# Four changes in a fused attention and expert kernel: the order of early score products, a bias add split by batch, row scaling on ScalarE, and some bank copies on VectorE

### What is the reference?

```python
# layer 0
scores = where(valid, (Q @ K.T) / 16, -1e9); y = softmax(scores) @ V        # x += tanh(g) * y
logits = h @ w_router.T; top = argmax(logits); score = sigmoid(max(logits))  # rows scaled by score
out = shared(h) + sum_e expert_e(score * h for the tokens of e)
# layer 1
q, k, v = h @ wq.T, ctx @ wk.T, ctx @ wv.T                 # 16 heads of 16
att = softmax(q @ k.T / 4) @ v
x = x + tanh(g) * (att @ wo.T + bo)                        # bo: the output bias
q, k, v = rope(h @ Wq), rope(h @ Wk_c @ Wk), h @ Wv_c @ Wv # self-attention, low-rank keys and values
x2 = h + softmax(q @ k.T / 4) @ v @ Wo
```

### What does the change do?

Four edits. (1) The cross attention's score products 0 and 1 are issued between the last pieces of keys and values, and the wait for three of those pieces' copies moves behind the quads' first score products; the output bias is added batch by batch inside the loop over quads instead of in one instruction ahead of it; and the queries of batch 1 are loaded before the second half of its keys. (2) Layer 0's scores of batch 2 are issued after the first batch's transposes. (3) The rows of batches 4 to 7 are scaled by ScalarE, after its first SiLU, instead of by VectorE. (4) In self-attention, nine copies out of bank 6, those that follow an even quad, are made by VectorE instead of ScalarE.

```diff
+SCORES_AFTER = {len(EARLY) - 3: [0], len(EARLY) - 2: [1]}
...
+def vector_copies(n):
+    return [p for p in bank6_self(n) if n % 2 == 0 and p[0] in "tCKQV"]
...
             load_k(1, 0)
-            load_k(1, 1)
             sp.wait_ge(s("c_qst0"), 128)
             load_q(1)
+            load_k(1, 1)
...
             for b in range(NB):
-                pool.wait_ge(s("b_xs"), b + 1)
+                if b < NB // 2:
+                    pool.wait_ge(s("b_xs"), b + 1)
+                else:
+                    pool.wait_ge(s("b_sig"), b - NB // 2 + 2)
...
                 nc.scalar.activation(sil[:, u % 2, 0:HALF], PB[GU_BANKS[u % 3][0]][:, 0:HALF], ACT.Silu).then_inc(s("b_sil"), 1)
+                if u == 0:
+                    act.wait_ge(s("b_sig"), 1)
+                    for b in range(NB // 2, NB):
+                        nc.scalar.activation(xs[:, b, 0:D], hN[:, b, :], ACT.Copy, scale=r1[:, 1, b:b + 1]) \
+                            .then_inc(s("b_sig"), 1)
...
             for n in range(4 * NB):
                 b, g = n // 4, n % 4
                 for w, c, i in bank6_self(n - 1):
-                    bank6_copy(w, c, i)
+                    if (w, c, i) not in vector_copies(n - 1):
+                        bank6_copy(w, c, i)
...
             nc.vector.tensor_copy(slot[:], r1[:, 7, :]).then_inc(s("b_slot"), 1)
-            for b in range(NB // 2, NB):
-                scaled_rows(b)
...
             link(nc.vector.tensor_scalar(grow[:], brow["bo"][0:T], tg[0:T, 1:2], None, ALU.mult))
-            link(nc.vector.tensor_tensor(x[:], x[:], grow[:].unsqueeze(1).to_broadcast([T, NB, D]), ALU.add))
+
+            def add_output_bias(b):
+                link(nc.vector.tensor_tensor(x[:, b, :], x[:, b, :], grow[:], ALU.add))
...
+                if g == 2:
+                    add_output_bias(b)
                 if b >= 1 and g == 1:
                     c_normalise(b - 1)
...
+            def vector_copy(w, b, i):
...
+                if w == "t":
+                    dve.wait_ge(s("c_turn"), 2 * b + 2)
+                    dve.wait_ge(s("c_y"), b - 1)
+                    nc.vector.tensor_copy(att_t[:, b % 2], bank3(6, KT, T)).then_inc(s("c_attT"), 1)
+                elif w == "Q":
+                    dve.wait_ge(s("qry"), 2 * KT + KT * b + i + 1)
+                    nc.vector.tensor_scalar(qT[:, i, cut], PB[6][:, 0:wide], float(DH) ** -0.5, None, ALU.mult).then_inc(s("qry_sb"), 1)
...
             for n in range(4 * NB):
                 b, g = n // 4, n % 4
+                for w, c, i in vector_copies(n - 1):
+                    vector_copy(w, c, i)
...
             first_scores(1)
             queries(2)
-            first_scores(2)
             constants(1)
...
-                if 3 <= i < NB:
+                if i < NB:
                     first_scores(i)
...
-            pe.wait_ge(s("c_vones"), 2)
-            for piece in EARLY[-len(KV_BANKS):]:
-                pe.wait_ge(s(read_out(piece)[0]), read_out(piece)[1])
-            pe.wait_ge(s("q_low"), 2 * KT)
...
                     early(n)
+                    for m in SCORES_AFTER.get(n, ()):
+                        scores(m)
                     n += 1
...
+            pe.wait_ge(s("c_vones"), 2)
+            pe.wait_ge(s("q_low"), 2 * KT)
+            early_read(len(EARLY) - 3)
...
-            for n in range(4 * AHEAD):
+            for n in range(2, 4 * AHEAD):
                 scores(n)
+            for m in (len(EARLY) - 4, len(EARLY) - 2, len(EARLY) - 1):
+                early_read(m)
```

More of the change, by code:

```diff
@@ L779, in _ @@
             pool.wait_ge(s("n_hN"), NB * (turn("e") + 1))
-            pool.wait_ge(s("b_xs"), NB + 1)
+            pool.wait_ge(s("b_xs"), NB // 2 + 1)
             pool.wait_ge(s("b_slot"), 3)
@@ L1486, in d_residual @@
                 nc.vector.tensor_tensor(hN[:, b, :], PB[6][0:T, 0:D], hN[:, b, :], ALU.add).then_inc(s("d_x2"), 1)
+            def vector_copy(w, b, i):
+                if w in "QCK":
+                    cut = slice(T * UNITS[b][0], T * UNITS[b][1])
+                    wide = cut.stop - cut.start
+                if w == "t":
[5 more added lines that the diff above has]
+                    nc.vector.tensor_scalar(qT[:, i, cut], PB[6][:, 0:wide], float(DH) ** -0.5, None, ALU.mult).then_inc(s("qry_sb"), 1)
+                elif w == "C":
+                    dve.wait_ge(s("c_qst1"), 64)
+                    dve.wait_ge(s("d_kvc"), b + 1)
+                    nc.vector.tensor_copy(kvcT[:, cut], PB[6][:, 0:wide]).then_inc(s("d_kvcsb"), 1)
+                elif w == "K":
+                    dve.wait_ge(s("d_k"), KT * b + i + 1)
+                    nc.vector.tensor_copy(krT[:, i, cut], PB[6][:, 0:wide]).then_inc(s("d_ksb"), 1)
+                elif w == "V":
+                    dve.wait_ge(s("d_v"), b + 1)
+                    if b < VBUF:
+                        dve.wait_ge(s("c_av"), NG * (b + NB - VBUF + 1))
+                    else:
+                        dve.wait_ge(s("d_av"), NG * (b - VBUF + 1))
+                    nc.vector.tensor_copy(vpad[0:T, b % VBUF, 0, :].rearrange("p (h c) -> p h c", c=32)[:, :, 0:DH],
+                                          PB[6][0:T, 0:D].rearrange("p (h c) -> p h c", c=DH)).then_inc(s("d_vsb"), 1)
             for n in range(4 * NB):
                 b, g = n // 4, n % 4
+                for w, c, i in vector_copies(n - 1):
+                    vector_copy(w, c, i)
                 if n == 4:
@@ L2019, in scores, with early_read @@
                    True, True).then_inc(s("c_s"), 1)
+            n = len(FIRST)
+            for half in range(3):
+                for _ in BEFORE[half][n if half == 0 else 0:]:
+                    if half and EARLY[n] == BEFORE[half][BETWEEN]:
+                        c_queries(half - 1)
+                    if EARLY[n] == KS[BACK[1][0]][0]:
+                        pe.wait_ge(s("ld_ctx1"), 48)
+                    early(n)
+                    for m in SCORES_AFTER.get(n, ()):
+                        scores(m)
+                    n += 1
+                if half < 2:
+                    ln_pe("c", range(NB // 4 * half, NB // 4 * (half + 1)))
+            def early_read(n):
+                pe.wait_ge(s(read_out(EARLY[n])[0]), read_out(EARLY[n])[1])
+            pe.wait_ge(s("c_vones"), 2)
+            pe.wait_ge(s("q_low"), 2 * KT)
+            early_read(len(EARLY) - 3)
             def self_scores(n):
```

### Where does the old version spend its time?

One profiled execution on the slowest core, in us unless ns is written; L12 is line 12 of the kernel. 1 busy time (PEld: TensorE's weight loads), 2 busy tenths in 40 slices (PEclk: granted clock), 3 DMA queues, 4 the chain that ended last, 5 costly groups with the idle time before them and its releaser, 6 DMA issues.

```text
span 510.5 us, 9060 instructions
## 1 busy us (share of the span) xinstructions
PE 477.6 (94%) x3274; PEld 322.0 (63%) x3274; DVE 263.6 (52%) x656; ACT 193.4 (38%) x483; POOL 146.6 (29%) x177
## 2 busy tenths in 40 slices
PE   8999898999999989999999998799899899999991
PEld 7477654445557668888888876677667574444440
DVE  4746552122134686566669886786642226124351
ACT  2333131111113445555565666889841122100000
POOL 2320114010117125423336333330010775002142
PEclk9999889999999989999999999999998999999997
DMA  7999904579974686974623544368440254011100
GB/s 243 418 316 417 401 32 117 185 301 381 406 272 132 207 251 197 278 242 153 202 93 123 163 133 118 131 195 288 148 191 0 79 163 121 1 56 37 30 17 20
DMA packets 33829, 92.61 MB, mean 181 GB/s; under 512 B 7949, under 2 KB 19149, under 8 KB 30584
## 3 DMA queue, kind: packets, MB, share of 16 engines
q1 hardware_dynamic: 27576, 79.82, 45.4%
q0 software_dynamic: 5776, 12.13, 7.7%
q10 hardware_dynamic: 432, 0.07, 0.1%
HBM read 73.91 MB, written 18.43 MB: 181 GB/s over the span
## 4 chain that ended last, share of the span: by engine, by line
PE 77%; DVE 10%; issue 4%; ACT 3%; DMA 2%; POOL 2%; POOLq 0%; SPq 0%; DVEq 0%; ACTq 0%
PE pb L1634 71%; DVE nmx L1440 1%; POOL xs_dram L679 1%; DVE prob L1447 1%; PE pb L1849 1%; DVE nmx L1384 1%; DMA hN<-yt_dram 1%; PE pb L1644 1%; DVE hN L1158 1%; DVE x L1327 1%; PE pb L1958 1%; PE pb L1813 1%; PE pb L2091 1%; DMA xs_dram<-arena,slot 1%; DVE ctxbuf L1400 1%
## 5 line engine op out<-in xcount | busy, mean ns | idle before, releaser
L1634 PE MATMUL pb<-split 128*100 128x362 f32 (+3 forms) x352 | 84.5, 323 | 2.5 <-DVE nmx L1384 1.6
L1634 PE MATMUL pb<-ring,big 128*116 (+1 forms) x232 | 76.8, 578 | 0.0
L1384 DVE TENSOR_REDUCE nmx<-pb 100x1 f32<-100x361 f32 x128 | 62.2, 526 | 24.1 <-PE pb L1634 22.6
L1634 PEld LDWEIGHTS pb<-split 128*100 128x100 f32 (+2 forms) x352 | 59.8, 179 | 10.9 <-DVE nmx L1384 4.4
L1634 PEld LDWEIGHTS pb<-ring,big 128*116 128x116 f32 (+1 forms) x232 | 31.2, 162 | 42.0 <-issue 40.9
L1022 ACT ACTIVATE big<-pb 121x400 f32<-121x400 f32 (+1 forms) x96 | 48.2, 505 | 18.7 <-PE pb L1634 16.0
L740 POOL TENSOR_TENSOR shift<-consts,nmx 100x400 fp32r<-100x400 f32 x32 | 28.3, 885 | 70.5 <-DVE nmx L1384 67.3
L1634 PE MATMUL pb<-hT,wgu 128*128 128x400 f32 (+1 forms) x112 | 36.4, 464 | 3.2 <-ACT tT L955 1.3
L1634 PE MATMUL pb<-shift 100*121 100x400 f32 (+1 forms) x96 | 34.7, 361 | 0.0
L659 POOL TENSOR_TENSOR rstd<-std,minus_half 100x2 f32<-100x2 f32 (+2 forms) x13 | 11.8, 905 | 69.8 <-DVE std L1476 36.8
L1634 PE MATMUL pb<-wdn,big 128*100 128x256 f32 x128 | 29.2, 380 | 1.3 <-DVE big L1513 1.3
(11 more groups left out here) (277 smaller groups left out, 839.1 us busy)
## 6 DMA issues: line engine op xcount, KB each, us to landing
ring<-in_e_gate_up SPq DMA_DIRECT2D x12, 1024.0 KB, 9.8
split<-kx_dram SPq DMA_DIRECT2D x16, 724.0 KB, 5.1
ring<-in_e_down SPq DMA_DIRECT2D x12, 512.0 KB, 6.8
kx_dram<-split POOLq DMA_DIRECT2D x16, 362.0 KB, 4.5
ctxbuf<-in_e_gate_up SPq DMA_DIRECT2D x4, 1024.0 KB, 13.1
ring<-in_w_experts SPq DMA_DIRECT2D x4, 1024.0 KB, 8.3
ctxbuf<-in_ctxT SPq DMA_DIRECT2D x5, 726.0 KB, 11.3
split<-qx_dram SPq DMA_DIRECT2D x32, 100.0 KB, 2.5
```

The costliest lines, as they stand in the source:

```text
L1384: nc.vector.tensor_reduce(nmx[:, t % 4, q:q + 1], PB[SB[n % 3]][0:T, 0:CTX], AX.X, ALU.max, negate=True) \
L1634: return nc.tensor.matmul(o, l, r, start=start, stop=stop)
```

### What were the times without the change?

| what | value |
|---|---|
| median of 3 runs | 509.9 us (508.43 to 510.93) |
| profiled execution, its own time | 512.28 us |
| its span | 510.5 us |
| TensorE (PE) matmul busy | 477.6 us, 94% |
| VectorE (DVE) busy | 263.6 us, 52% |
| ScalarE (ACT) busy | 193.4 us, 38% |
| GpSimd (POOL) busy | 146.6 us, 29% |
| mean granted TensorE clock | 0.98 of full speed |

### What was predicted before the run?

TensorE was taken to bound the kernel, its matmuls covering 477.6 of 510.5 us, so only gaps could be won. Gains of 1.5, 0.5, 0.7 and 1.5 us sum to 4.2: 505.7 us, between 502.0 and 509.3.

### What happened to the run time?

Change in run time: +1.0%.

The changed kernel takes 515.76 us, median of 6 runs (513.75 to 516.12), against 510.33 us (508.15 to 510.93) for the kernel before: the ratio is 1.010, with a 95% interval of 1.0071 to 1.013. It is slower by one per cent where 505.7 us was forecast.

What follows compares the result with a forecast made beforehand.

Steps and rivals of the forecast that it cites:

- the first term of the sum: Cross attention's start: first maximum about 2.5 us sooner, the eighth about 1.5 us sooner; counted as 1.5 us won.
- the eight adds: Output bias per batch in cross attention: cost little, since VectorE is busy 41.78 of 64 us there.
- The gap in layer 0: Layer 0: moved scores fill the 0.51 us in which TensorE waited for ScalarE's copy; 0.5 us won.
- The scatter: First scatter starts right behind VectorE's last scaled rows; without those rows up to 1.1 us returns, counted as 0.7.
- The copies: Self-attention: TensorE waits for ScalarE's bank copies; moving nine to VectorE wins 1.5 us.
- The prediction's own way to a slower kernel: Self-attention: nine copies and later bias adds lengthen VectorE's chain by some 4 us, ending at 511 us; slower: chance 0.08.

### Why was the prediction wrong?

It forecast 505.7 us from four gains of 1.5, 0.5, 0.7 and 1.5 us. The kernel takes 515.76 us against 510.33, and none of the four gains reached the end.

**Main cause: an earlier start ran into a transfer.** The step that failed is the first term of the sum: that the eighth maximum ends 1.5 us sooner and that cross attention is then 1.5 us ahead. The early part was nearly right, as the first diagonal came 1.4 us sooner (184.85 us against 186.21). But the cross attention of batch 1 needs queries that travel through memory, and the prediction left them out. Before, the last of these transfers landed at 191.9 us while the first product on them started at 192.24: there were 0.3 us to win, not 1.5. In the changed kernel it landed at 193.7, and TensorE stood there for 3.48 us. With the early products and the split bias as the only change the kernel took 514.88 us (ratio 1.0101, 1.0067 to 1.0136), with a wait of 5.69 us at that place, and this alone is as much as the whole loss. In every trace with a wait for queries it ends within 0.2 us of their last landing: 193.7 and 193.78, 192.4 and 192.49, 192.5 and 192.57, 193.2 and 193.24, 191.6 and 191.67, and 182.5 and 182.70 where the transfers were put in another order.

**The wait cost more than its gain.** From the start of the last query projection to the first transposes of cross attention's results took 34.1 us instead of 31.2. Two things make the 2.9 us: a later landing and the clock. The part up to batch 1's first product took 16.0 us before and 17.2 after, a loss of 1.2. The part behind it took 15.2 us before and 16.9 after, a loss of 1.7, at a granted clock of 0.57 from 194 to 198 us where it had been 1.00. The second loss repeats: this part took 15.2 to 15.3 us in the five traces whose wait there was 0.86 us or less, and 16.9 to 17.0 in the three with a wait of 3.07 us or more. The kernel before also ran at 0.58 for 4 us, from 186 to 190, but until 186.6 TensorE was held by the maxima there, and behind that the low clock cost it some 0.5 us: from its first product with a diagonal to the last one ahead of batch 1 it took 4.6 us (187.41 to 192.00), the changed kernel at full clock 4.1 (185.76 to 189.86). The change moved the slow stretch into dense work. The Trainium skill's page "TensorE: Matmul & The Clock Gate" describes this in its section "HAM oscillation — how this bites in real kernels": a kernel that waits for a DMA finds its clock at half rate afterwards. The traces agree, with 0.57 behind a wait of 3.48 us and 0.50 at the end of one of 5.69 and behind it.

Why the queries landed later is only partly known. In the changed kernel their four loads began at the same time as before (185.5 us), but the third issue took 1.96 us instead of 0.59, so the last was issued 1.4 us later, and it took 4.9 us to land instead of 4.5. From the start of the last query projection to batch 1's first product took 16.0 us before, 17.2 with the whole change, 16.8 with the load order put back and 19.9 with the early products and the split bias alone; but it also took 17.1 with the split bias alone, 16.4 with the load order alone and 15.4 with the copies alone, where no product is early, so about 1 us of such a difference comes without them. One thing goes with the long landings: where GpSimd's first store of keys, which follows the diagonals, was issued ahead of the last query load, that load took 4.9, 5.3 and 7.3 us to land; where it was issued behind it, 2.5 to 5.0. No run isolated it.

**Splitting the bias isn't free.** The prediction took the eight adds to cost little, as VectorE was busy 41.78 of 64 us. Seven of them cost nothing that the traces show. One costs 0.7 us, in a place that an average over the stage does not show: the changed kernel is 3.26 us behind where the kernel before is at 272 us, and 3.96 us behind where that is at 290. Between the two VectorE rotates queries and keys between the maxima, and TensorE waits for it. Changed kernel first, then the kernel before:

```profile
279.82 0.41 DVE L1369 TENSOR_TENSOR x<-x,grow 100x256 f32<-100x256 f32 x1
280.27 1.11 DVE L1429 TENSOR_TENSOR ctxbuf<-ctxbuf 128x400 f32<-128x400 f32 x1
...
279.99 0.96 POOL L750 TENSOR_TENSOR shift<-consts,nmx 100x400 fp32r<-100x400 f32 x1 [0.36 <-DVE nmx L1401]
```

```profile
276.55 0.56 DVE L1412 TENSOR_TENSOR ctxbuf<-ctxbuf 128x400 f32<-128x400 f32 x1
...
276.71 1.11 POOL L740 TENSOR_TENSOR shift<-consts,nmx 100x400 fp32r<-100x400 f32 x1 [0.36 <-DVE nmx L1384]
```

The add takes 0.41 us, and the rotation behind it 1.11 instead of 0.56, while GpSimd makes a diagonal. In the kernel before it was the diagonal beside the rotation that took longer, 1.11 us instead of 0.96; why is not shown. From the first transposes of cross attention's results to the first maximum of self-attention, all five kernels with the split bias took 99.02 to 99.06 us, the three without it 98.32 to 98.36: 0.7 us. With the split bias as the only change the kernel took 512.25 us (ratio 1.0031, 1.0000 to 1.0062).

**The gap in layer 0 was filled and opened elsewhere.** The prediction let the moved scores fill a wait of 0.51 us. They did, but a new and longer wait of 0.67 us came with them: VectorE copies the second half of the score constants only after its work on batch 2's scores, and the second batch's transposes wait for that copy, as they are written to the bank that it reads.

**The scatter was not held by the scaled rows.** The prediction read a delay of 1.1 us between the slots and the first scatter as VectorE's four row scalings, because they ended when the scatter began. With the rows on ScalarE the scatter still starts 1.10 us behind the slots, and TensorE's wait for the gathered rows is 1.5 us instead of 1.35. The two times only happened to meet: in the code the first scatter waits for the slots and for the first batch's rows, not for the four that were moved.

**The copies changed the name of a wait.** The prediction counted 1.5 us for moving nine of ScalarE's copies to VectorE. TensorE waited 1.0 and 1.3 us for two kinds of them; it now waits 1.7 and 1.3 us for the same two on VectorE, and all its waits for such copies fell only from 4.7 to 4.2 us. Self-attention took 71.20 us against 71.26, so the 1.5 us are absent. With these copies as the only change the kernel took 511.57 us (ratio 1.0025, 0.999 to 1.0061), which shows neither gain nor loss.

The prediction's own way to a slower kernel, a longer chain on VectorE that ends at 511 us, put the cost in self-attention, which got no longer; what it names is real for the bias alone, 0.7 us. The order in which batch 1's queries and keys are loaded has no part: exchanged alone, the kernel took 509.92 us (ratio 0.9994, 0.9959 to 1.0029), and put back in the changed kernel it left 515.39.

A shorter way for the queries might turn the earlier start into a gain; no run has one. Loading batch 1's keys ahead of batch 0's queries isn't it: the wait at batch 1's first product vanished, one of 4.02 us came at batch 0's, and the kernel took 514.56 us (ratio 1.0069, 1.0035 to 1.0103).

### What carries over to other kernels?

Before moving work forward, look for the next thing that the work behind it needs, and subtract its landing time from its first use: that slack (here 0.3 us), not the size of the gap that is closed, bounds the gain. A gap closed ahead of a transfer comes back as a wait at the transfer, and a long wait of TensorE is paid again in the clock of what follows: here waits of 3.07 to 5.69 us cost 1.6 to 1.8 us more behind them, one of 0.86 us nothing. An average of busy time hides the one place where an added instruction is waited for. That two times meet in a trace is no dependency; check in the code which semaphore the late instruction waits for, and how long the same step takes elsewhere.

### What did the runs show of the hardware?

Four loads of 100 KB each, one batch's queries, took 2.4 to 2.5 us to land where the loads of the keys had been issued 9 us earlier, 3.9 to 4.5 behind two loads of 724 KB of keys that had been issued 4 us earlier, and 6.1 to 6.6 us where these had been issued 1.3 us earlier. The Trainium skill's page "DMA: Bandwidth & Descriptors" says in its section "Queues, rings and completion order" that each DMA engine takes the descriptors of a ring in order. The run with the keys ahead fits that, at 6.1 to 6.6 us against 2.4 to 2.5, but a share of the bandwidth would lengthen the loads as well, and no run tells the two apart; two of the four landed at 180.2 and 180.8 us, before the second load of keys at 181.1.

At the lower clock (0.50 granted from 194.5 to 197 us), the same four matmuls of the key projection took 2.62 us instead of 1.38.
